# Causal attention: the query projection of a double step moved behind the first half's scores on TensorE, its eviction behind the first exponential on ScalarE

**Trace summary.** One profiled execution on the slowest core, in us unless ns is written; L12 is line 12 of the kernel. 1 busy time (PEld: TensorE's weight loads), 2 busy tenths in 40 slices (PEclk: granted clock), 3 DMA queues, 4 the chain that ended last, 5 costly groups with the idle time before them and its releaser, 6 DMA issues. The chain is left out here.

```text
span 1359.6 us, 20345 instructions
## 1 busy us (share of the span) xinstructions
PE 1096.9 (81%) x6665; PEld 809.7 (60%) x6668; DVE 1001.7 (74%) x2651; ACT 651.0 (48%) x1446; POOL 672.4 (49%) x819
## 2 busy tenths in 40 slices
PE   3954679999999789999856777556888777999997
PEld 3741356767677667888644444434555365788886
DVE  4567757676767489999865773376788479999987
ACT  1425565666666253444253543224565554444443
POOL 1113146787877496666523324622111087566664
PEclk9985599999999988999967998868999968999999
DMA  6510000000000111111115410016551021101112
GB/s 209 157 37 1 1 1 1 1 2 1 1 1 1 46 49 47 47 47 47 39 57 168 145 43 1 1 61 144 128 128 29 3 64 61 47 32 40 42 36 63
DMA packets 51119, 68.95 MB, mean 51 GB/s; under 512 B 9107, under 2 KB 33504, under 8 KB 50199
## 3 DMA queue, kind: packets, MB, share of 16 engines
q1 hardware_dynamic: 49671, 67.36, 17.6%
q10 hardware_dynamic: 1344, 0.30, 0.1%
HBM read 53.17 MB, written 14.17 MB: 50 GB/s over the span
## 5 line engine op out<-in xcount | busy, mean ns | idle before, releaser
L1468 POOL CAST e_h_high<-e_h 128x512 fp32r<-128x512 f32 x288 | 257.3, 923 | 136.9 <-ACT e_h L1642 134.0
L1534 DVE TENSOR_TENSOR e_h_low<-e_h,e_h_high 128x512 fp32r<-128x512 f32 x288 | 253.8, 938 | 22.2 <-POOL e_h_high L1468 14.7
L1642 ACT ACTIVATE e_h<-bank,w_L_b 128x512 f32<-128x512 f32 x160 | 108.6, 690 | 117.6 <-PE bank L1666 117.5
L2317 ACT ACTIVATE L_prob<-bank 128x512 f32<-128x512 f32 x192 | 111.0, 601 | 83.8 <-PE bank L2451 67.0
L2229 DVE TENSOR_REDUCE L_nmax<-bank 128x2 f32<-128x512 f32 x192 | 125.0, 680 | 31.3 <-PE bank L2435 31.2
L1221 ACT ACTIVATE ca_prob<-ca_sm,ca_mx 128x128 f32<-128x128 f32 (+1 forms) x256 | 113.7, 446 | 55.6 <-DVE ca_mx L1124 32.6
L1642 ACT ACTIVATE e_h<-bank 128x512 f32<-128x512 f32 x128 | 76.4, 599 | 101.6 <-PE bank L1666 94.3
L1664 PE MATMUL bank<-e_x_high,e_first_high 128*128 128x512 f32 x288 | 117.1, 407 | 3.0 <-ACT e_h L1642 3.0
L1060 POOL TENSOR_SCALAR ca_prob<-ca_prob,ca_rden 128x256 f32<-128x256 f32 x128 | 118.7, 927 | 0.0
L1059 POOL TENSOR_SCALAR ca_prob<-ca_prob,ca_rden 128x128 f32<-128x128 f32 x128 | 77.7, 607 | 81.2 <-DVE ca_rden L1134 81.2
L1665 PE MATMUL bank<-e_x_low,e_first_high 128*128 128x512 f32 x288 | 116.1, 403 | 0.0
(11 more groups left out here) (392 smaller groups left out, 2447.1 us busy)
## 6 DMA issues: line engine op xcount, KB each, us to landing
e_gate_row<-e_gate_rows SPq DMA_DIRECT2D x64, 256.0 KB, 3.2
L_rows_of_pairs<-L_parts SPq DMA_DIRECT2D x96, 128.0 KB, 1.9
L_qs<-L_rows_of_pairs SPq DMA_DIRECT2D x16, 384.0 KB, 5.0
L_ks<-L_rows_of_pairs SPq DMA_DIRECT2D x16, 384.0 KB, 6.8
e_raw<-in_L_W SPq DMA_DIRECT2D x20, 256.0 KB, 3.0
e_raw<-in_L_up_w SPq DMA_DIRECT2D x8, 256.0 KB, 4.0
e_raw<-in_L_down_w SPq DMA_DIRECT2D x8, 256.0 KB, 4.6
L_ctxT<-in_ctxT SPq DMA_DIRECT2D x2, 768.0 KB, 5.0
```

Of the source, the lines that this page charges most:

```text
L1468: nc.gpsimd.tensor_copy(h_high[n % 2][:, c, :], h[n % 2][:, c, :]).then_inc(high_r, 1)
L1534: nc.vector.tensor_tensor(h_low[n % 2][:, c, :], h[n % 2][:, c, :], as_f32(h_high[n % 2][:, c, :]), ALU.subtract).then_inc(low_r, 1)
L1642: nc.scalar.activation(h[n % 2][:, c, :], k.bank[UPS[(4 * n + c) % NU]][:], act_fn, bias=w["L3_b1"][:, u:u + 1] if bias else 0.0).then_inc ...
```

**Timings so far.**

| what | value |
|---|---|
| time, median of 3 runs | 1361.53 us (1360.28 to 1362.97) |
| profiled execution, its own time | 1361.39 us |
| span of the profile | 1359.6 us |
| busy over the whole span: TensorE, VectorE, ScalarE, GpSimd | 81%, 74%, 48%, 49% |
| exponentials (L1221), 256 activations | 446 ns mean of one |
| reciprocals (L1134), 64 of them, in 180 to 452 us | 171 ns mean of one |
| evictions of the units: queries, keys, values | 687, 671, 565 ns mean of one |

**Reference program.**

```python
Q = jnp.einsum('bsd,hdk->bhsk', queries, WQ) + bQ[None, :, None, :]
K = jnp.einsum('btd,hdk->bhtk', keys, WK) + bK[None, :, None, :]
V = jnp.einsum('btd,hdv->bhtv', values, WV) + bV[None, :, None, :]
scores = jnp.einsum('bhsk,bhtk->bhst', Q, K) / math.sqrt(Q.shape[-1])
allowed = causal_ok[None, None, :, :] & pad_ok[:, None, None, :]
attn = jax.nn.softmax(jnp.where(allowed, scores, NEG), axis=-1)
heads = jnp.einsum('bhst,bhtv->bhsv', attn, V)
concat = heads.transpose(0, 2, 1, 3).reshape(Bq, Sq, -1)
return concat @ WO + bO
```

**Change tried.** On TensorE the first unit of a double step, the query projection, is issued after `scores(2 * d)` and no longer before it. On ScalarE each of the first two evictions moves back by one exponential: the queries' behind `exponentials(2 * d, 0)`, the keys' behind `exponentials(2 * d, 1)`. The eviction of the values keeps its place. No instruction is added or removed.

```diff
                 for d in range(DOUBLES):
+                    exponentials(2 * d, 0)
                     for unit in plan[d][:1]:
                         scalar_unit(act, unit)
-                    exponentials(2 * d, 0)
+                    exponentials(2 * d, 1)
                     for unit in plan[d][1:2]:
                         scalar_unit(act, unit)
-                    exponentials(2 * d, 1)
                     exponentials(2 * d + 1, 0)
                     for unit in plan[d][2:]:
                         scalar_unit(act, unit)
@@
                         transposes(back)
+                    if d < DOUBLES:
+                        scores(2 * d)
                     for unit in plan[d][:1]:
                         tensor_unit(pe, unit)
-                    if d < DOUBLES:
-                        scores(2 * d)
                     for g, n in quarters(d):
```

**Effect.** Change in run time: +1.6%.

The changed kernel took 1384.16 us (median of 4 runs, 1379.01 to 1391.04) against 1362.24 us before (median of 4 runs): a ratio of 1.0162, with a 95% interval of 1.0132 to 1.0192. It is slower by 1.6%, 21.9 us. The profiled execution took 1384.24 us, with a span of 1382.5 us.

The account below looks back on a forecast made before the run. The single projection bank was taken to bind the three units, making a plain double step 8.12 us instead of 7.14. 24 times 0.98 gives 23.5 us, smaller terms about cancelling: 1384 us, range 1373 to 1395.

Parts of the forecast that it names:

- The main cause: Single projection bank: query eviction moves behind the first exponential, so key matmuls, 0.27 us ahead of it before, must wait.
- this loop: Plain double step, one first exponential to the next, through the query eviction and key matmuls: 8.12 us, 0.98 above 7.14.
- The gain that was offered in exchange: Plain double step: scores no longer wait for the query projection, so VectorE's 0.82 us of idle time can go.
- The strongest way to the other side: Value unit's slack absorbs key unit's wait; a quarter of VectorE's 0.82 us in 24 steps: about 1357 us; faster 0.08.
- The steps after an output pair: The step after an output pair loses less than a plain one; with the first two steps, a few us off.
- The hand-over: Semaphore latency of the added hand-over adds about as much as the steps losing less take off, a few us.
- the sum of plain steps: Double steps projecting queries, without output projections: 24 times 0.98 us gives 23.5 us.
- The first two intervals: First two double steps projecting queries: claimed to lose less than plain ones, part of a few us taken off.
- the six with output projections: Six of thirty double steps projecting queries: held by TensorE, should hardly change.

**Why the prediction was right, and which of its terms were not.**

**The main cause, forecast and shown.** The three projections of a double step share one PSUM bank, so the key matmuls may start only when ScalarE has evicted the queries. The change put that eviction behind the first exponential. With the queries' eviction alone put back ahead of it, and everything else of the change kept, the kernel took 1362.32 us, the time of before (1362.72 us beside it, ratio 1.0001, 0.9976 to 1.0026), and with the whole change 1384.16. With the keys' eviction alone put back it still took 1388.69 us, and with TensorE's new order alone 1359.91. So the loss of 21.9 us hangs on the place of one eviction of 0.67 us.

**Why so small a move costs 0.9 us a double step.** TensorE works in order. While the key matmuls wait for the bank, the value products and the value projection behind them stand still too. The prediction summed this loop leg by leg at 8.12 us; the trace after has 8.05:

| leg | predicted, us | in the trace after, us |
|---|---|---|
| first exponential to query eviction | 0.89 | 0.89 |
| query eviction to key matmuls | 0.69 | 0.72 |
| key matmuls to value matmuls | 2.32 | 2.35 |
| value matmuls to the copy of the turned probabilities | 1.65 | 1.66 |
| the copy and the reciprocals, to the mask | 1.13 | 0.99 |
| mask to the next first exponential | 1.44 | 1.44 |

The one leg that differs by more than 0.03 us is the copy with the reciprocals: the reciprocal is shown from 399.93 for 0.17 us and the copy from 399.05 for 0.96, so the two overlap in the records. The legs could be taken from the trace before because no instruction changed; only what each waited for did. On the order of the two engines the Trainium skill (PSUM — Partial Sum Buffer, Engine vs sequencer instructions) states that ScalarE's queue is strict FIFO, and that matmuls start and complete in program order. The trace agrees: the value products start at 395.94, 0.90 us behind the key matmuls at 395.04, and 0.87 us behind them in the trace before.

**The gain that was offered in exchange: mis-sized.** The prediction noted 0.82 us of VectorE's idle time for the scores, which could go. It did go, but in a plain step it was worth almost nothing: with TensorE's new order alone such a step took 7.10 to 7.11 us and not 7.14. TensorE's own sequence fills 7.10 of 7.10 us of the step there, so the next limit lay 0.03 us below the old one. The strongest way to the other side, about 1357 us, let the value unit's slack absorb the key unit's wait and rested on a quarter of that idle time, 0.2 us a step. The wait was not absorbed: ScalarE in turn waited 0.66 us for the value unit. And the median of the kernel with only the favourable half of the change, 1359.91 us, did not reach 1357.

**The steps after an output pair: half right.** The prediction let the step after two double steps with output projections lose less than a plain one. That step did, by a little: it went from about 8.05 to 8.74 us, 0.7 more, where the 15 plain ones lost 0.87 in the mean. But the step behind it, which was counted as a plain one, went from about 7.34 to 8.75, 1.4 us more. The two together lose 2.1 us where two plain steps lose 1.7, so nothing comes off here. In the 8.5 us of the first of them VectorE is busy for 7.87 us, which suggests that its other work, the normalisation for the next layer, meets the later chain; this was not tried by itself.

**The hand-over: mis-sized.** The prediction added a few us for the semaphore latency of the new hand-over from ScalarE to TensorE, from no row. The leg that holds it, from the query eviction to the key matmuls, took 0.72 us in place of 0.69: 0.03 us a step, under 1 us in 24.

**Two terms missing.** The third interval from one query eviction to the next lost 2.3 us and the end of the stage, from its last query eviction on, 3.0 us, and neither is in the sum of plain steps. Both go with a lower granted clock of TensorE (last section). Neither is shown to come from the moved eviction: with TensorE's new order alone the third interval took 16.86 us (13.50 before, 15.76 with the whole change), and with both evictions moved but TensorE's order kept the end of the stage took 36.9 us, as before. The first two intervals (-0.01 and +0.23 us) and the six with output projections (+0.2 us in all) stayed as forecast.

So it was partly luck that the forecast total of 22.5 us (1384 less 1361.53) came out near the measured 21.9: 24 plain steps of 0.98 us were counted, 23.5 us; 19 intervals gave 17.2 in the profiled execution, and the third interval and the end of the stage gave 5.3 there.

**What to carry to other kernels.**

Where several results pass through one buffer in turn, the eviction that frees it is part of the next producer's path: before moving an eviction back, read how long after it the next matmul starts, and what else stands behind that matmul in its engine's order. Idle time on an engine is worth only the distance to the next limit, so look at the busiest engine's own sequence in that stage before counting it as a gain. A change of order can be priced leg by leg from the trace before, but the legs are to be joined in the new order, and the steps that carry extra work priced by themselves.

**What the runs showed of the hardware that was not expected.**

The cost of a wait on TensorE can exceed the wait, since a stretch of lower granted clock can follow it. With both evictions moved and TensorE's order kept, the key matmuls waited for the query eviction 24 times, 2.45 us the first time and 1.64 to 1.92 us the others. Behind 12 of these waits the clock stayed at 1.00 through the step, but in the 5 us from 249 us on, where a wait of 1.92 us ended, it was 0.66 in the mean of its two levels, 1.2 and 2.4 GHz, and sixteen value products took 2.83 us in place of 1.52.

The clock also fell in places that these waits do not explain. In the third interval it is 0.70 in the changed kernel, from 195 to 211 us. But it is 0.85 there before the change, from 194 to 207, and 0.73 with TensorE's new order alone, from 192.2 to 209.1, where no matmul waits for a query eviction. The tail of the stage, after the last wait for a query eviction, shows a lower clock too. The longest wait in it, in the kernel before and then in the kernel after:

```profile
453.27 0.88 PE L1312 MATMUL bank<-w_ident,ca_prob 128*128 128x128 f32 x6 [1.84 <-POOL ca_prob L1060]
```

```profile
472.84 0.88 PE L1312 MATMUL bank<-w_ident,ca_prob 128*128 128x128 f32 x6 [1.84 <-POOL ca_prob L1060]
```

Its window, in the same order:

```profile
447.00:466.50 19.50, 15.45 (x122) 12.46 (x122) 6.56 (x16) 1.30 (x6) 6.30 (x10) 1.00 0.00 1
```

```profile
468.00:490.60 22.60, 19.43 (x119) 15.53 (x117) 5.81 (x15) 0.00 (x0) 4.93 (x8) 0.77 0.00 1
```

(Start and end, length, busy time of PE, PEld, DVE, ACT and POOL, then granted clock, DMA share and GB/s.) The wait is the same, 1.84 us, but about the same number of matmuls took 19.43 us of TensorE's time in place of 15.45. The Trainium skill (TensorE: Matmul & The Clock Gate, What's actually happening) describes the throttled state of the clock as the default, which activity releases. The traces bear this out in part: a step in which TensorE never idled had a clock of 1.00, but of two waits of 1.92 us, which ended at 240.59 and 249.75 us, only the second was followed by the lower clock. Why the clock fell at these places and not behind equal waits elsewhere was not settled by these runs.
